# Row maxima sent in two halves of the heads, and stack loads cut into one piece a head

**Profile.** The page is one execution under the profiler, slowest core; times in us unless marked ns, Lnnn a source line. Parts: engine busy times, 40 slices in busy tenths (PEclk is TensorE's granted clock), DMA queues, the critical chain, the costliest instruction groups (busy, mean ns, idle before and its releaser), DMA issues. The chain is left out here.

```text
span 1440.1 us, 26185 instructions
## 1 busy us (share of the span) xinstructions
PE 1149.1 (80%) x9520; PEld 861.0 (60%) x9520; DVE 911.2 (63%) x2609; ACT 550.7 (38%) x1090; POOL 449.0 (31%) x443
## 2 busy tenths in 40 slices
PE   1266666676687999999999899999898878888775
PEld 1234444453455777776777677777677666666554
DVE  1368877776767656667566756665865676666432
ACT  5022222221234444664445545455444323333221
POOL 2011111131114432433334533332333453333222
PEclk9986666665777989999899989999989878888877
DMA  2433333334524454334553445532423332223100
GB/s 58 64 60 65 62 60 64 63 72 85 107 56 114 96 99 77 83 76 92 93 107 68 110 88 99 100 64 60 99 67 73 88 85 63 62 61 71 24 17 22
DMA packets 101352, 107.03 MB, mean 74 GB/s; under 512 B 22104, under 2 KB 90856, under 8 KB 97000
## 3 DMA queue, kind: packets, MB, share of 16 engines
q1 hardware_dynamic: 101224, 105.35, 35.5%
HBM read 74.82 MB, written 29.83 MB: 73 GB/s over the span
## 5 line engine op out<-in xcount | busy, mean ns | idle before, releaser
L1110 DVE TENSOR_REDUCE peak<-bank 128x1 f32<-128x320 f32 (+1 forms) x544 | 262.9, 497 | 197.2 <-PE bank L694 194.0
L694 PE MATMUL bank<-stacks 97*128 97x64 bf16 (+1 forms) x1280 | 209.8, 264 | 102.5 <-DMA stacks<-k_terms 51.7
L694 PEld LDWEIGHTS bank<-stacks 97*128 97x128 bf16 x1280 | 84.9, 109 | 196.5 <-DMA stacks<-k_terms 56.1
L960 ACT ACTIVATE p_lat<-bank 128x512 f32<-128x512 f32 x256 | 148.3, 601 | 116.3 <-PE bank L727 114.0
L1331 POOL TENSOR_TENSOR h_t_lo<-h_full,h_t_hi 128x512 fp32r<-128x512 f32 x96 | 123.5, 1287 | 95.0 <-DVE h_t_hi L1209 95.0
L1261 POOL TENSOR_TENSOR c_t_lo<-c_raw,c_t_hi 128x256 fp32r<-128x256 f32 x32 | 23.3, 728 | 388.8 <-DVE c_t_hi L977 388.8
L590 PE MATMUL bank<-w_hi,h_t_hi 128*128 128x256 f32 x384 | 118.3, 308 | 11.5 <-POOL h_t_lo L1331 11.3
L751 PE MATMUL bank<-p_ctx,va_ctx 128*32 128x256 f32 x1280 | 118.2, 446 | 11.1 <-DVE o_t L1147 10.7
L721 PE MATMUL bank<-stacks 99*64 99x256 bf16 x640 | 81.9, 357 | 52.0 <-DMA stacks<-peak_t 51.9
L590 PE MATMUL bank<-y_t_hi,w_hi 128*128 128x256 f32 x384 | 118.3, 308 | 3.8 <-POOL y_t_lo L1325 3.5
L727 PE MATMUL bank<-stacks 99*128 99x256 bf16 x512 | 105.3, 298 | 8.3 <-ACT p_lat L960 4.8
(11 more groups left out here) (132 smaller groups left out, 2986.3 us busy)
## 6 DMA issues: line engine op xcount, KB each, us to landing
stacks<-k_terms SPq DMA_DIRECT2D x96, 160.0 KB
q_terms<-q_term SPq DMA_DIRECT2D x192, 64.0 KB
stacks<-q_terms SPq DMA_DIRECT2D x32, 384.0 KB
w_raw<-in_w SPq DMA_DIRECT2D x38, 256.0 KB, 3.4
stacks<-q_terms SPq DMA_DIRECT2D x32, 256.0 KB
k_terms<-k_term SPq DMA_DIRECT2D x96, 80.0 KB
x_in<-y_out SPq DMA_DIRECT2D x24, 256.0 KB, 4.9
xc<-x_in SPq DMA_DIRECT2D x24, 256.0 KB, 4.2
```

Source lines behind the costliest of these rows:

```text
L694: last = pe.matmul(tile(S0, n)[:, i * cfg.keys:(i + 1) * cfg.keys], stack_q(s)[0:KS, h0 + i, t * P:(t + 1) * P], stack_k(s)[0:KS, (h0 + i) ...
L960: act.activation(dst.rearrange("p a s -> p (a s)"), src, ACT.Exp).then_inc(exp_done, 1)
L1110: dve.tensor_reduce(peak[:, t, h0:h0 + cfg.spu], src, AX.X, ALU.max).then_inc(peak_done, 1)
```

**Old kernel.**

| what | value |
|---|---|
| median of 3 runs | 1432.31 us |
| the profiled execution: its time, its span | 1441.92 us, 1440.1 us |
| TensorE busy | 1149.1 us, 80% of the span |
| VectorE busy | 911.2 us, 63% |
| ScalarE busy, GpSimd busy | 550.7 us, 38%; 449.0 us, 31% |
| granted TensorE clock, mean | 0.842 |
| DMA packets, moved | 101352, 107.03 MB |

**Computes.**

```python
# layer 0: grouped heads, 32 query heads, 8 key heads of 8; layer 3: 16 heads of 16, tokens normed first, boolean mask
q, k, v = tokens @ Wq + bq, context @ Wk + bk, context @ Wv + bv
scores = einsum('bhqd,bhkd->bhqk', q, k) * scale + mask     # tokens 256, context keys 64
out = einsum('bhqk,bhkd->bhqd', softmax(scores), v) @ Wo + bo + tokens
# layer 0: layer norm of out; layer 3: out + gelu(layer_norm(out) @ fc_w + fc_b) @ proj_w + proj_b
# layers 1 and 2: 16 heads of 16; the 256 tokens are the latents, the 64 rows of the context come from outside
h = concatenate([ctx, latents])                             # 320 keys
attn = softmax(where(full_mask, einsum(q, k of h) / 16, -inf))
out = rmsnorm(attn @ v @ out_w + out_b + latents)
x = gelu(out @ mlp_w1 + mlp_b1) @ mlp_w2 + mlp_b2 + latents
```

**Change tried.** In stage S the scores are computed in another order: both query tiles of the first half of the heads, then both of the second half. The maxima of each half are negated, split, turned and copied by themselves, and sent in one transfer a half, which writes both rows of the stack for its heads; stage O waits for the first half at its start and for the second half in its middle. In DRAM each head's row of query or key terms is followed by 32 unused elements, and the loads of the stacks no longer flatten heads and positions. The table of start times is new throughout; only the lines nearest to the change are shown of it.

```diff
@@ -53,6 +53,7 @@
 KS = MASK_ROW + 1
 KST = MAX_ROW + 2
 NEG = -1.0e30
+GAP = 32
 VW = 32
 ONES = 16
 MAGIC = float(0x5F3759DF)
@@ -78,6 +79,7 @@
         self.spu = 1 if latent else 8
         self.st_group = 5 if latent else 1
         self.s_uses = QT * heads // self.spu
+        self.half = heads // 2
         self.st_uses = self.st_group * self.groups
         self.ot_uses = self.groups // 2
         self.norm_steps = 15 if norm == "ln" else 16
@@ -87,13 +89,22 @@
             ["ctx k", "x", "q"] + (["k", "v"] if latent else []) + ["ctx v"])}
         self.m_back = self.ot_uses
         self.m_proj, self.m_nt, self.m_h, self.m_out = (self.m_back + i for i in (1, 2, 3, 7))
-        self.uses = {S0: self.s_uses + QT, T0: self.st_uses, O0: self.groups, A0: len(self.a_use),
+        self.uses = {S0: self.s_uses + 2, T0: self.st_uses, O0: self.groups, A0: len(self.a_use),
                      M0: self.ot_uses + 2 + (6 if mlp else 0)}
 
         self.width = {"q": D, "k": self.kvw, "v": self.kvw, "o": D}
         if mlp:
             self.width.update(w1=FF, w2=D)
 
+
+
+    def score_use(self, n):
+
+        return n + (n >= self.neg_use(0))
+
+    def neg_use(self, half):
+
+        return self.s_uses + 1 if half else self.s_uses // 2 + (2 if self.latent else 1)
 
 
 S0, T0, O0, A0, M0 = 0, 2, 4, 5, 6
@@ -123,80 +134,81 @@
...
-    "A q.store":       ( 19.439,  14.456,  16.824),
-    "A k.store":       (  8.780,  15.874,  19.919),
-    "A load":          ( 32.252,  19.736,  25.793),
-    "S score":         ( -0.071,  -0.793,   2.486),
-    "S score+":        (  3.954,   0.963,   7.624),
-    "S max":           (  2.779,   0.474,   5.425),
-    "S neg":           ( 34.663,  32.784,  29.190),
-    "S neg.turn":      ( 28.985,  30.797,  31.258),
-    "S neg.out":       ( 36.849,  39.919,  39.032),
-    "S neg.load":      ( 33.157,  31.284,  48.863),
-    "O st":            ( -2.514,   3.057,   5.329),
-    "O st+":           (  2.657,   0.803,   0.010),
+    "A q.store":       ( 10.321,  15.183,  21.424),
+    "A k.store":       (  4.075,  15.304,  22.180),
+    "A load":          ( 28.366,  18.609,  29.652),
+    "S score":         ( -0.342,  -0.321,   3.332),
+    "S score+":        (  3.862,   0.962,   7.349),
+    "S max":           (  2.260,   0.828,   5.045),
+    "S neg":           ( 15.675,  15.671,  13.077),
+    "S neg+":          ( 14.457,  15.801,  16.291),
+    "S neg.turn":      ( 16.255,  16.654,  14.648),
+    "S neg.out":       ( 17.547,  17.607,  16.589),
+    "S neg.load":      ( 20.959,  60.980,  19.791),
+    "O st":            ( -2.774,   3.033,   7.384),
+    "O st+":           (  4.016,   0.812,   0.541),
...
@@ -239,7 +251,8 @@
 
     repeat("S", "score", cfg.s_uses)
     repeat("S", "max", cfg.s_uses, "score")
-    chain("S", "neg", "neg.turn", "neg.out", "neg.load")
+    for unit in ("neg", "neg.turn", "neg.out", "neg.load"):
+        repeat("S", unit, 2, "neg")
 
     for g in range(cfg.groups):
         base = time["O group+"] * g
@@ -410,8 +423,8 @@
         p_lat = sb("p_lat", [P, 6, QT, S])
         p_ctx = sb("p_ctx", [P, 2, 2, S])
         peak = sb("peak", [P, QT, H_MAX])
-        neg_peak = sb("neg_peak", [P, QT, 2, H_MAX], BF16)
-        peak_t = sb("peak_t", [H_MAX, 2, QT, P], BF16)
+        neg_peak = sb("neg_peak", [P, 2, QT, H_MAX], BF16)
+        peak_t = [sb(f"peak_t{i}", [H_MAX, S], BF16) for i in range(2)]
         o_t = sb("o_t", [P, H_MAX // 4, S])
         o_rec = sb("o_rec", [P, 2, 2, QT, 4])
         o_tok = sb("o_tok", [P, QT, D])
@@ -444,9 +457,9 @@
 
 
         NL = len(LAYERS)
-        q_dram = [nc.dram_tensor(f"q_terms{c.n}", (B, NTERM, c.dh, c.heads, S), BF16, kind="Internal").ap()
+        q_dram = [nc.dram_tensor(f"q_terms{c.n}", (B, NTERM, c.dh, c.heads, S + GAP), BF16, kind="Internal").ap()
                   for c in LAYERS]
-        k_dram = [nc.dram_tensor(f"k_terms{c.n}", (B, NTERM, c.dh, c.kvheads, c.keys), BF16, kind="Internal").ap()
+        k_dram = [nc.dram_tensor(f"k_terms{c.n}", (B, NTERM, c.dh, c.kvheads, c.keys + GAP), BF16, kind="Internal").ap()
                   for c in LAYERS]
         x_dram = [x] + [nc.dram_tensor(f"x_in{n}", (B, S, D), F32, kind="Internal").ap()
                         for n in range(1, NL)] + [out]
@@ -468,10 +481,10 @@
             "k_written", lambda c: 16 * NTERM * c.kc)
         stack_loaded = paired("stack_loaded", lambda c: 16 * c.stack_dmas)
         masks_loaded = paired("masks_loaded", lambda c: 48 * (c.mask == "add"))
-        max_loaded = paired("max_loaded", 32)
+        max_loaded = [paired(f"max_loaded{half}_", 16) for half in range(2)]
         s_masked = counted("s_masked", lambda c: c.s_uses * (c.mask == "add"))
         peak_done = counted("peak_done", lambda c: c.s_uses)
-        neg_h, neg_done, peak_t_ready = counted("neg_h", QT), counted("neg_done", QT), counted("peak_t_ready", QT)
+        neg_h, neg_done, peak_t_ready = (counted(n, 2) for n in ("neg_h", "neg_done", "peak_t_ready"))
         st_masked = counted("st_masked", lambda c: c.st_uses * (c.mask == "add"))
         exp_done = counted("exp_done", lambda c: c.st_uses)
         o_t_ready = counted("o_t_ready", lambda c: c.groups)
@@ -533,9 +546,10 @@
             if stage == O0:
                 return o_t_ready, n + 1
             if stage == S0:
-                if n < cfg.s_uses:
-                    return (s_masked if cfg.mask == "add" else peak_done), n + 1
-                return peak_t_ready, n - cfg.s_uses + 1
+                for half in range(2):
+                    if n == cfg.neg_use(half):
+                        return peak_t_ready, half + 1
+                return (s_masked if cfg.mask == "add" else peak_done), n + (n < cfg.neg_use(0))
             if stage == T0:
                 return (st_masked if cfg.mask == "add" else exp_done), n + 1
             if n < cfg.m_back:
@@ -553,6 +567,14 @@
         def tile(stage, n):
             return banks[slot(stage, n)]
 
+        def score_at(cfg, n):
+
+            per = cfg.s_uses // 4
+            return n // per % 2, n // (2 * per) * cfg.half + n % per * cfg.spu
+
+        def turned_peaks(cfg, half):
+            return tile(S0, cfg.neg_use(half))[:, :].bitcast(BF16)[0:cfg.heads, 0:S]
+
         def wait_free(eng, s, stage, n):
 
             before = n - RING[stage]
@@ -687,32 +709,33 @@
                 cfg = s.cfg
                 if n == 0:
                     pe.wait_ge(stack_loaded[s.par], after(stack_loaded[s.par], s, ALL))
-                wait_free(pe, s, S0, n)
-                per_tile = cfg.heads // cfg.spu
-                t, h0 = n // per_tile, n % per_tile * cfg.spu
+                use = cfg.score_use(n)
+                wait_free(pe, s, S0, use)
+                t, h0 = score_at(cfg, n)
                 for i in range(cfg.spu):
-                    last = pe.matmul(tile(S0, n)[:, i * cfg.keys:(i + 1) * cfg.keys],
+                    last = pe.matmul(tile(S0, use)[:, i * cfg.keys:(i + 1) * cfg.keys],
                                      stack_q(s)[0:KS, h0 + i, t * P:(t + 1) * P],
                                      stack_k(s)[0:KS, (h0 + i) * cfg.kvheads // cfg.heads, :], start=True, stop=True)
-                last.then_inc(bank_full[slot(S0, n)], 1)
-
-            def peaks_turn(s, _):
-
-                cfg = s.cfg
+                last.then_inc(bank_full[slot(S0, use)], 1)
+
+            def peaks_turn(s, half):
+
+                cfg = s.cfg
+                use = cfg.neg_use(half)
+                wait_free(pe, s, S0, use)
+                pe.wait_ge(neg_done, after(neg_done, s, half + 1))
                 for t in range(QT):
-                    wait_free(pe, s, S0, cfg.s_uses + t)
-                    pe.wait_ge(neg_done, after(neg_done, s, t + 1))
-                    for a in range(2):
-                        last = pe.transpose(tile(S0, cfg.s_uses + t)[:, :].bitcast(BF16)[0:cfg.heads, a * P:(a + 1) * P],
-                                            neg_peak[:, t, a, 0:cfg.heads], ident16[:, :])
-                    last.then_inc(bank_full[slot(S0, cfg.s_uses + t)], 1)
+                    last = pe.transpose(turned_peaks(cfg, half)[:, t * P:(t + 1) * P],
+                                        neg_peak[:, half, t, 0:cfg.heads], ident16[:, :])
+                last.then_inc(bank_full[slot(S0, use)], 1)
 
             def scores_t(s, n):
 
 
                 cfg = s.cfg
-                if n == 0:
-                    pe.wait_ge(max_loaded[s.par], after(max_loaded[s.par], s, ALL))
+                if n % (cfg.st_uses // 2) == 0:
+                    loaded = max_loaded[n // (cfg.st_uses // 2)][s.par]
+                    pe.wait_ge(loaded, after(loaded, s, ALL))
                 g, i = n // cfg.st_group, n % cfg.st_group - 1
                 wait_free(pe, s, T0, n)
                 if i < 0:
@@ -1092,42 +1115,41 @@
 
             def maximum(s, n):
                 cfg = s.cfg
-                per_tile = cfg.heads // cfg.spu
```

(162 more changed lines are left out.)

**Outcome.** The edit cost 3.0% of the run time.

The changed kernel takes 1473.78 us (median of 4 runs, 1473.24 to 1474.25), the kernel before 1431.17 us beside it: a ratio of 1.0297, 95% interval 1.0279 to 1.0315. It is slower by some 42 us, where 20 us less was forecast and 1450 us was the top of the range. The profiled execution of the kernel before took 1441.92 us, some 10 us above its median, so that profile shows a slower kernel some 10 us too near to it and a faster one some 10 us too far.

The account below looks back on a forecast made before the run. No engine alone was taken to bound the kernel; TensorE's waits for maxima and key loads (51.9 and 51.7 us) were attacked. 27 us less, minus 7 us of dearer loads, gave 20 us: 1412 us, range 1385 to 1450.

Parts of the forecast that it names:

- dearer loads: Stack loads in smaller pieces: about 89,000 for 5,400, same bytes; 7 us booked as cost against the gain.
- slow case: Stack loads: 83,000 extra pieces at 81 ns, a sixth staying before the scores; waits grow 60 us, 1465 us; slower: 0.25.
- the 27 us won: TensorE's waits for maxima (51.9 us) and for a stack's last key load (51.7 us): estimated 27 us less.
- gain from the clock: First and last layers, where TensorE's clock was low: freed stretches may raise it, 2 us booked.
- wait for maxima: TensorE idles until maxima are turned, copied and landed; with halves some 25 of 51.9 us expected back.

**Why the prediction was wrong.**

**The pieces were the cause, and their term was mis-sized by a factor of ten.** The prediction booked 7 us for dearer loads, a figure that it worked out from no row, on the ground that a queue busy 35.5% has room. Undoing the pieces alone in the changed kernel, with the gap behind each row that came with them, so that each partition's row is loaded whole again, takes it from 1.0297 to 0.9732 of the kernel before, some 80 us; adding them alone to the kernel before makes that 4.1% slower, 59 us. A mean share says nothing of the load that TensorE waits for. A stack's loads come in a burst, once for each of the 32 pairs of layer and sequence; in the one looked at, with whole rows, it lasts some 15 us with the DMA engines already full, and in the changed kernel some 17. TensorE waited for key loads 108.6 us in the changed kernel and 65.8 with the same orders and whole rows. Whether smaller pieces alone do it, or the new row pitch in DRAM has a part, no run separates.

**The price of a packet was lower than the prediction's slow case assumed, its effect larger.** The packets were counted rightly, near 185,000 forecast and 184,168 measured. The slow case priced each extra one at 81 ns and let a sixth stay on the path, for 1465 us. Its sum doesn't come out: a sixth of 13 us for 32 sequences is some 70 us and not 60. That would have given 1475 us, near the measured time, but by luck, as the price, the share and the 27 us won were all off. From the changed kernel and the one with whole rows it is 21 ns: 16 engines x (0.422 x 1472.0 - 0.364 x 1405.0) us over 83,712 packets, or 3.4 us a sequence. But more than half of that stays, where a sixth was assumed: the 67.0 us between the two profiles are 2.1 us a sequence. The range should have covered this case, which was written down and stood 15 us above its top.

**A lower clock is part of the harm.** The prediction booked 2 us of gain from the clock. Of the 67.0 us between the changed kernel and the one with whole rows, 25.2 are TensorE's busy time for the same 9520 matmuls. From 450 to 1000 us the granted clock was 0.91 with pieces and 0.96 without, and TensorE did fewer matmuls in that time (4278 for 4566). Over the whole span it was 0.826 to 0.835 in the four runs of the changed kernel and 0.857 to 0.872 in the four with whole rows. That the longer waits brought it down was not isolated.

**The wait for maxima went as forecast, and its gain didn't.** The prediction wanted 25 of 51.9 us back; 45.3 went. But the kernel with halves, whole rows in the loads and the old table of start times took 1.0131 of the kernel before. What TensorE no longer waited for maxima (7.0 us) it waited for the keys of a stack: 96.0 us for 51.7. With the new times the halves brought nothing that the runs can tell (0.9732 with them, 0.9774 with one trip of maxima; intervals overlap). The first layer shows it. TensorE's idle spells there, with halves, new times and whole rows, then with one trip, new times and whole rows:

```profile
135.93 0.37 PE L728 MATMUL bank<-ident,neg_peak 128*32 128x128 bf16 x2 [4.89 <-DVE neg_peak L1142]
143.86 0.41 PE L716 MATMUL bank<-stacks 97*128 97x64 bf16 x8 [1.89 <-DMA stacks<-k_terms]
```

```profile
138.27 0.58 PE L706 MATMUL bank<-ident,neg_peak 128*32 128x128 bf16 x4 [4.98 <-DVE neg_peak L1119]
146.45 0.63 PE L721 MATMUL bank<-stacks 99*64 99x256 bf16 x8 [2.54 <-DMA stacks<-peak_t]
```

The wait for the negated maxima is as long with two trips as with one, and behind it another DMA takes the place of the maxima. What sets the pace of the first layer then wasn't isolated.

**The new table of start times was the large gain, and was booked at 2 us, for the clock alone.** With one trip of maxima and whole rows in the loads it took the kernel to 0.9774, 32 us less. Much of that is TensorE's busy time for the same 9520 matmuls, at a higher granted clock (0.856 to 0.870 for 0.826 to 0.850): 38.3 of the 53.7 us between one pair of profiles, and 16.3 of 35.1 in the other, with halves. The waits for maxima, keys and negated maxima together gave back only 8.7. Why the new order gets the higher clock stays open. Times and halves together gave 38 us (0.9732), and the pieces took some 80, which makes the 42 us measured.

**The longer issue is no explanation for the latent layers.** SyncE took 5.9 us to issue a stack's nine loads in the changed kernel, 4.3 with whole rows. With whole rows and twice the issues (8.5 us) the kernel took 2.8% more than with nine, but nothing of it in the latent layers: these took 671.4 us for 675.0, where the pieces made them 718.8. In the profiles it fell on the first layer (9.8 us) and the last (16.1), where the pieces cost 19.7 and 3.5. What the longer issue adds to the 19.7 stays open.

The Trainium skill's page "DMA: Bandwidth & Descriptors", section "Specifications", gives 512 bytes and more as the size for line rate. By that row alone pieces of 512 and 640 bytes would have been free. The measurement says otherwise: the 83,712 extra packets, all but 14,208 of them of these two sizes, took 21 ns each in the mean, with the gap that came with them. Its section "Issuing engines are not separate DMA queues" calls the sequencer's time to initiate a DMA usually small relative to the DMA itself. The trace agrees for one stack, 4.3 us of issue in a burst of some 15; yet nine more issues a sequence made the kernel 2.8% slower.

**What to carry to other kernels.**

Price a change in the size of DMA pieces at the burst that an engine waits for, not at the mean share of the queue: look at the windows of that load first, and if the engines are full there, count on much of what the added packets cost staying on the path (here 2.1 of 3.4 us a sequence). Undoing one wait is worth only what the next one in line leaves, so look at which wait stands behind it before booking the difference. When a change carries a new order of the units besides, price it by itself: here it was worth 32 us, and the halves nothing that the runs can tell.

**What was not expected of the hardware.**

- Extra packets of 512 and 640 bytes (128 in two layers' keys) took 21 ns of an engine each on top of the same bytes, by the kernels with and without pieces and gap. The queue's busy time went from 36.4% of 1405.0 us to 42.2% of 1472.0.
- The issue of a load got longer with its pieces: the key loads' median on SyncE's queue rose from 420 to 608 ns, the query loads' from 422 to 627.
- The tokens' loads for residuals, issued behind a stack's loads, took 8.8 us to land in the changed kernel (median), 7.7 with whole rows in the same order, and 3.5 in the kernel before, which issued them some 7 us after a stack's last load instead of some 1.4. With one trip of maxima and the new times, where they again go out some 7 us behind it, they took 3.3.
